# Attention outputs brought into heads' rows by small DMAs and normalised once a batch

### What is the reference?

```python
x = x + tanh(g_xattn) * attention(layernorm(x), ctx_1024, mask)      # 16 heads of 8, 256 queries, 1601 keys, 8 batches
x = x + tanh(g_ffn) * ffn(layernorm(x))                              # 128 -> 512 -> 128, fake-quantised weights + LoRA

# attention
scores = einsum('bhqd,bhkd->bhqk', q, k) / sqrt(8) + mask
ctx = einsum('bhqk,bhkd->bhqd', softmax(scores), v).transpose(0, 2, 1, 3).reshape(8, 256, 128)
return ctx @ Wo + bo
```

### What does the change do?

`v_op` gets eight columns of ones a head in place of one, so that rows 32h+8 to 32h+15 of a unit's output all hold the sum. Eight DMAs a unit, on SyncE's queue, carry the rows of output into `o_num` and the rows of sums into `o_den`, both with 8 rows a head in the order of the heads. Once a batch VectorE takes the reciprocal of `o_den` in place, and a product of the two on GpSimd (on VectorE for the last batch) gives `oT`, which `project_o` reads as before. Both transposes, their copies and the division per unit are gone; the places in `ORDER` change, and `project_o` moves from the batch's first following unit to its second.

```diff
-    MX_STEP, O_STEP, OT_STEP, Y_STEP = 3, 4, 8, 11
+    MX_STEP, INV_STEP, Y_STEP = 3, 2, 8
...
-            if t_ == O_STEP:
-                ORDER.append(("o", g_))
-            if g_ == 0 and t_ == OT_STEP:
-                ORDER.append(("b",))
-            if g_ == 0 and t_ == Y_STEP:
+            if g_ >= 2 and t_ == MX_STEP + 1:
+                ORDER.append(("none", g_))
+            if g_ == 1 and t_ == Y_STEP:
                 ORDER.append(("y",))
...
+            def pack_o(u):
+                par, g = u % 2, u % G
+                sp.wait_ge(o_done, u + 1 + 4)
+                if g == 0:
+                    sp.wait_ge(oT_ready, u // G + 1)
+                for h in range(HG):
+                    rows = slice(HD * (HG * g + h), HD * (HG * g + h + 1))
+                    sp.dma_start(o_num[rows, :], o_raw[32 * h:32 * h + HD, par, :]).then_inc(o_packed[par], 16)
+                    sp.dma_start(o_den[rows, :], o_raw[32 * h + HD:32 * h + 2 * HD, par, :]).then_inc(o_packed[par], 16)
...
                 if u + 1 < G * B:
                     load_max(u + 1)
+                if u:
+                    pack_o(u - 1)
...
+            pack_o(G * B - 1)
...
-                link(nc.gpsimd.memset(v_op[:, lo:hi, :, :, HD:HD + 1], 1.0))
+                link(nc.gpsimd.memset(v_op[:, lo:hi, :, :, HD:2 * HD], 1.0))
...
-            def normalise(u, slot):
-                turned = o_t.rearrange("p (t j r) -> p t j r", t=QT, j=HG)
-                pool.wait_ge(o_ev, u + 1)
-                link(nc.gpsimd.tensor_tensor(o_inv[:, :, :], turned[:, :, :, HD], one_neg[:, :, :], ALU.pow))
...
+            def normalise(n_):
+                pool.wait_ge(o_inv_ready, n_)
+                pool.wait_ge(y_ps, n_)
+                nc.gpsimd.tensor_tensor(oT, o_num, o_den[:, :], ALU.mult).then_inc(oT_ready, 1)
...
                 act.wait_ge(pv_done, KT * (u + 1) + 4)
+                if u > 1:
+                    act.wait_ge(o_packed[par], 16 * 2 * HG * (u // 2))
                 act.activation(o_raw[:, par, :], bank(PV_BANK)[:, 0:S], ACT.Copy).then_inc(o_done, 1)
-            def take_turned(i, g, bank_):
...
-            def take_oT(n_, bank_):
...
+            def invert(n_):
+                for p in range(2):
+                    dve.wait_ge(o_packed[p], 16 * 2 * HG * 2 * n_)
+                ins = nc.vector.reciprocal(o_den[:, :], o_den[:, :])
+                ins.then_inc(o_inv_ready, 1)
...
+                    if g == 1 and t == INV_STEP and i:
+                        invert(i)
...
-            normalise(B * G, G - 1, PV_BANK)
-            take_oT(B, PV_BANK)
+            invert(B)
+            normalise_last()
             take_x(2)
             take_y(B, PV_BANK)
...
-            def turn_o(u, par, bank_):
...
-            def turn_back(n_, bank_):
...
-                    if g == 0 and t == Y_STEP:
+                    if g == 1 and t == Y_STEP:
                         ring_free(("y",), i)
                         project_o(i, ring_bank(("y",)))
...
             def feed_forward():
-                turn_o(B * G, 1, PV_BANK)
                 widen(1)
-                turn_back(B, PV_BANK)
                 turn_x(2)
                 narrow(0)
                 project_o(B, PV_BANK)
```

More of the change, by code:

```diff
@@ L168, in flamingo_block @@
         half_neg = sb("half_neg", [P, B * QT], fp32)
-        one_neg = sb("one_neg", [P, QT, HG], fp32)
         ln_sum = sb("ln_sum", [P, B * QT], fp32)
@@ L217, in flamingo_block @@
         w0 = 0
-        oT = work[:, w0:w0 + S]
+        o_num = work[:, w0:w0 + S]
+        o_den = sb("o_den", [P, S], fp32)
         w0 = w0 + S
@@ L232, in flamingo_block @@
         o_raw = work[:, o_rest:o_rest + 2 * S].rearrange("p (b s) -> p b s", b=2)
-        o_q = work[:, o_rest + 2 * S:o_rest + 2 * S + QT * D].rearrange("p (t d) -> p t d", t=QT)
+        oT = work[:, o_rest + 2 * S:o_rest + 3 * S]
         blT_pj = sb("blT_pj", [RANK, D], fp32)
-        o_inv = sb("o_inv", [P, QT, HG], fp32)
         inv_s = sb("inv_s", [P, 4], fp32)
@@ L331, in flamingo_block @@
         o_done = sem("o_done")
-        o_turned = sem("o_turned")
-        o_norm = sem("o_norm")
-        oT_ps = sem("oT_ps")
+        o_packed = [sem(f"o_packed{p}") for p in range(2)]
+        o_inv_ready = sem("o_inv_ready")
         oT_ready = sem("oT_ready")
@@ L344, in flamingo_block @@
         work_set = sem("work_set")
-        o_ev = sem("o_ev")
         y_ev = sem("y_ev")
@@ L578, in _ @@
             nc.gpsimd.memset(half_neg[:, :], -0.5)
-            nc.gpsimd.memset(one_neg[:, :, :], -1.0)
             link(nc.gpsimd.memset(ones_m[:, :], 0.0))
@@ L585, in _ @@
             nc.gpsimd.memset(x_all[:, 0:QT, :], 0.0).then_inc(work_set, 1)
-            nc.gpsimd.memset(work[:, o_rest:o_rest + 2 * S + QT * D], 1.0).then_inc(work_set, 1)
+            nc.gpsimd.memset(oT, 1.0).then_inc(oT_ready, 1)
             def rstd_x(part):
@@ L693, in unit @@
                 u = G * i + g
-                if g == 1:
+                if g == 2:
                     add_y(i)
@@ L697, in unit @@
                     split_max(u + 1, (g + 1) % 2)
-                normalise(u, (g - 1) % G)
+                if g == 1 and i:
+                    normalise(i)
                 if not (last and g == G - 1):
@@ L849, in take_o @@
                 act.wait_ge(pv_done, KT * (u + 1) + 4)
+                if u > 1:
+                    act.wait_ge(o_packed[par], 16 * 2 * HG * (u // 2))
                 act.activation(o_raw[:, par, :], bank(PV_BANK)[:, 0:S], ACT.Copy).then_inc(o_done, 1)
-            def take_turned(i, g, bank_):
[L855 to L860, removed]
-            def take_oT(n_, bank_):
-                act.wait_ge(oT_ps, n_ + 1)
-                act.activation(oT, bank(bank_)[:, 0:S], ACT.Copy).then_inc(oT_ready, 1)
             def take_y(n_, bank_):
                 act.wait_ge(y_ps, n_ + 1)
-                act.wait_ge(o_norm, G * n_ + 2)
+                if not isinstance(n_, int) or n_:
+                    act.wait_ge(mid_ready, n_)
                 act.activation(o_t, bank(bank_)[:, 0:QT * D], ACT.Copy, scale=tgates[:, 0:1]).then_inc(y_ev, 1)
@@ L881, in unit @@
                         take_o(G * i + g - 1, (g - 1) % 2)
[L882 to L886, removed]
+                    if g == 1 and t == Y_STEP + LOOK:
                         take_y(i, ring_bank(("y",)))
@@ L920, in link @@
                 dve.wait_ge(dve_chain, n[0])
-            for s_, d_ in ((pv_done, 4), (o_done, 4), (out_stored[0], 16), (out_stored[1], 16), (o_norm, 1), (out_ready, 1)):
+            for s_, d_ in ((pv_done, 4), (o_done, 4), (out_stored[0], 16), (out_stored[1], 16), (out_ready, 1)):
                 dve.sem_inc(s_, d_)
@@ L1030, in chunk, with normalise_last @@
                                             AX.X, ALU.max, negate=True).then_inc(mx_ready, 1)
[L1032 to L1044, removed]
+            def invert(n_):
[3 more added lines that the diff above has]
+                ins.then_inc(o_inv_ready, 1)
+            def normalise_last():
+                dve.wait_ge(o_inv_ready, B)
+                dve.wait_ge(y_ps, B)
+                nc.vector.tensor_tensor(oT, o_num, o_den[:, :], ALU.mult).then_inc(oT_ready, 1)
             def take_y(n_, bank_):
@@ L1113, in prepare @@
                     quantise(0, wf_in, wf_r)
-                if t == KT + O_STEP + 2:
+                if t == KT + 6:
                     quantise(1, wp_in, wp_r)
@@ L1253, in _ @@
             pe.wait_ge(consts, 3)
-            pe.wait_ge(work_set, 2)
+            pe.wait_ge(work_set, 1)
             pe.wait_ge(q_ops_set, 2)
@@ L1283, in ring_free @@
                 n = PLACE[what] - RING
-                if isinstance(i, int) and i == B - 1 and ORDER[n] == ("m", G - 1) and n > 0:
+                while ORDER[n][0] == "none" or isinstance(i, int) and i == B - 1 and ORDER[n] == ("m", G - 1) and n > 0:
                     n -= RING
@@ L1289, in ring_free @@
                     pe.wait_ge(exp_done, 2 * (KT * G) * i + 2 * (KT * (G * (n < 0) * -1 + g) + t) + hb + 1)
-                elif was[0] == "o":
-                    pe.wait_ge(o_ev, G * j + was[1] + 1)
                 elif was[0] == "m":
                     pe.wait_ge(mx_ev, G * j + was[1] + 2)
-                elif was[0] == "b":
-                    pe.wait_ge(oT_ready, j + 1)
                 else:
@@ L1431, in prepare @@
                 if t == KT + 9:
-                    pe.wait_ge(o_norm, G * B + 1)
                     turn_x(0)
```

### What did one profiled run look like?

The page is one execution under the profiler, slowest core; times in us unless marked ns, Lnnn a source line. Parts: engine busy times, 40 slices in busy tenths (PEclk is TensorE's granted clock), DMA queues, the critical chain, the costliest instruction groups (busy, mean ns, idle before and its releaser), DMA issues.

```text
span 664.4 us, 17026 instructions
## 1 busy us (share of the span) xinstructions
PE 623.3 (94%) x6822; PEld 269.4 (41%) x6822; DVE 549.0 (83%) x652; ACT 547.2 (82%) x1092; POOL 277.3 (42%) x490
## 2 busy tenths in 40 slices
PE   5979988999999999999999999999999999999998
PEld 4755542333333333333333333333333333333487
DVE  6966766999999999999999999999999999974141
ACT  4745657999999999999999999999999999996453
POOL 3034433584257426642754284438342722270100
PEclk9978997999999999999999999999999999998899
DMA  8999982555554253427243624362524342000001
GB/s 302 304 317 311 312 286 104 108 111 137 129 127 100 52 139 87 100 52 172 55 103 64 168 63 107 60 167 54 117 55 123 56 101 51 3 2 2 1 25 42
DMA packets 47355, 77.53 MB, mean 117 GB/s; under 512 B 9872, under 2 KB 32440, under 8 KB 47275
## 3 DMA queue, kind: packets, MB, share of 16 engines
q1 hardware_dynamic: 45176, 71.35, 40.6%
q10 hardware_dynamic: 2098, 5.06, 2.5%
HBM read 49.54 MB, written 26.53 MB: 115 GB/s over the span
## 4 chain that ended last, share of the span: by engine, by line
PE 62%; DVE 18%; ACT 9%; issue 4%; DMA 4%; SPq 1%; ACTq 0%; POOL 0%; POOLq 0%; DVEq 0%
PE ps L1343 23%; DVE mx_part L1022 16%; PE ps L1325 13%; PE ps L1277 12%; ACT pt L879 8%; PE ps L1185 2%; PE ps L1193 2%; PE ps L1383 2%; PE ps L1396 2%; DMA k_scr<-pt 1%; PE ps L1302 1%; DMA bv_col<-in_L_xattn_bv 1%; PE ps L1176 1%; DMA k_op<-ext_sb 1%; DMA mx_scr<-mx_bf 1%
## 5 line engine op out<-in xcount | busy, mean ns | idle before, releaser
L1022 DVE TENSOR_REDUCE mx_part<-ps 128x2 f32<-128x800 f32 (+1 forms) x512 | 482.2, 987 | 52.3 <-PE ps L1277 41.8
L879 ACT ACTIVATE pt<-ps 128x512 f32<-128x512 f32 (+1 forms) x832 | 451.9, 596 | 52.9 <-PE ps L1325 39.6
L1343 PE MATMUL ps<-pt,v_op 128*32 128x256 f32 (+1 forms) x3328 | 269.1, 395 | 7.8 <-issue 7.8
L1277 PE MATMUL ps<-k_op,q_ops 54*128 54x400 bf16 (+1 forms) x1024 | 174.7, 338 | 1.9 <-DMA k_op<-ext_sb 1.9
L1325 PE MATMUL ps<-q_ops,k_op 54*128 54x256 bf16 (+1 forms) x1664 | 164.4, 276 | 6.4 <-ACT pt L879 2.0
L1343 PEld LDWEIGHTS ps<-pt,v_op 128*32 128x32 f32 (+1 forms) x3328 | 66.9, 108 | 101.8 <-ACT pt L879 51.7
L1277 PEld LDWEIGHTS ps<-k_op,q_ops 54*128 54x128 bf16 x1024 | 49.5, 93 | 123.4 <-issue 62.5
L1325 PEld LDWEIGHTS ps<-q_ops,k_op 54*128 54x128 bf16 (+1 forms) x1664 | 57.2, 96 | 103.0 <-ACT pt L879 82.3
L634 POOL CAST mx_bf<-mx_t 8x128 bf16<-8x128 f32 x32 | 9.0, 281 | 188.6 <-ACT mx_t L845 177.3
L656 POOL TENSOR_TENSOR o_inv<-work,one_neg 128x8 f32<-128x8 f32 x32 | 52.7, 1646 | 20.4 <-ACT work L860 17.6
L603 POOL CAST k_pool<-k_pool 128x1601 bf16<-128x1601 f32 x7 | 10.7, 1522 | 53.0 <-DMA k_pool<-k_scr 46.4
(11 more groups left out here) (164 smaller groups left out, 442.0 us busy)
## 6 DMA issues: line engine op xcount, KB each, us to landing
k_scr<-k_pool SPq DMA_DIRECT2D x24, 400.2 KB, 5.7
k_op<-k_scr SPq DMA_DIRECT2D x64, 150.1 KB
k_op<-k_scr SPq DMA_DIRECT2D x64, 100.1 KB
v_scr<-v_op SPq DMA_DIRECT2D x8, 768.0 KB
q_ops<-q_scr SPq DMA_DIRECT2D x128, 48.0 KB
v_in<-v_scr SPq DMA_DIRECT2D x8, 768.0 KB
k_pool<-k_scr SPq DMA_DIRECT2D x7, 800.5 KB, 7.6
work<-in_ctx ACTq DMA_DIRECT2D x6, 768.0 KB
```

The source lines that it names most:

```text
L879: act.activation(pt[0:r, slot, hb * BANK:(hb + 1) * BANK], bank(step_bank(g, t, hb))[0:r, :], ACT.Exp).then_inc(exp_done, 1)
L1022: nc.vector.tensor_reduce(mx_part[:, g % 2, :, pr, qt, n], ps[:, 2 * (c % 2):2 * (c % 2) + 2, 0:hi - lo], AX.X, ALU.max).then_inc(s1_done, 1)
L1277: m = nc.tensor.matmul(outs[hb], q1_op[half(hb, 0, KR), slot, pr, qt * P:(qt + 1) * P], kv_k[half(hb, 0, KR), slot, pr, lo:hi], start=(arm ...
L1343: m = nc.tensor.matmul(bank(PV_BANK)[32 * h:32 * h + 32, 0:S], v_op[0:r, g, t, h, :], pt[0:r, (KT * g + t) % 4, (h % 2) * BANK + (h // 2) ...
```

### What were the times without the change?

| | before |
|---|---|
| median of 3 runs | 669.23 us (665.12 to 669.6) |
| the profiled execution's own time | 666.16 us |
| its span | 664.4 us |
| PE busy | 623.3 us, 94% |
| DVE busy | 549.0 us, 83% |
| ACT busy | 547.2 us, 82% |
| POOL busy | 277.3 us, 42% |
| chain that ended last | PE 62%, DVE 18%, ACT 9%, issue 4%, DMA 4% |
| SyncE's queue, for L472 (the next unit's loads, on ScalarE's copy) | 77.4 us of waiting in 15 units, from 300 to 550 us |

### Faster or slower?

New time over old: 1.0562, so slower.

| | before | after |
|---|---|---|
| median | 668.42 us | 707.65 us (702.34 to 715.05) |
| ratio, 95% interval | | 1.0562 [1.0512, 1.0613] |
| span of the profiled execution | 664.4 us | 707.8 us |
| PE, DVE, ACT, POOL busy | 623.3, 549.0, 547.2, 277.3 us | 629.4, 559.1, 537.3, 221.6 us |
| chain that ended last | PE 62%, DVE 18%, ACT 9%, DMA 4%, SyncE's queue 1% | PE 43%, DMA 16%, SyncE's queue 15%, DVE 8%, ACT 7% |

What follows compares the result with a forecast made beforehand. TensorE was taken to set the pace, with VectorE and ScalarE close behind. From 669 us, minus 10 for removed work, plus 2, came 661 us, between 652 and 669; chances 0.57 faster by over 1%, 0.32 within 1%, 0.11 slower.

Steps and rivals of the forecast that it cites:

- Eight transfers a unit were taken as harmless: SyncE's eight small transfers, issued after the unit's maxima are sent and needed one or two units later, got no cost among units.
- The strongest way to the other side: 256 extra transfers share SyncE's queue with maxima and keys; second sweep waits 0.7 us a unit, 678 us; slower got 0.11.
- TensorE sets the pace of the units: Between 106 and 600 us: TensorE busy 96.6% of a 16.0 us unit, VectorE 94.2% and ScalarE 92.1% close behind.
- the removed 17 us: TensorE's transposes of unit outputs and batch results: 0.57 us a unit over about 30 units, the ceiling of the gain.
- A reciprocal of 128x256 takes half a microsecond: VectorE, once a batch: estimated from a 0.49 us operation of that shape; seven, 3 us at most, take back 1 to 2.
- the 10 us of the forecast: Gain among the units: half to two thirds of TensorE's 17 us ceiling, as engines hand banks to one another.
- At the end the new path is even or 1 to 2 us longer: Last output copy to projection, 4.4 us before: eight transfers, a reciprocal and a product take the place of TensorE's work.

### Why was the prediction wrong?

The forecast was 661 us. The main cause of the measured 707.65 us (5.6% slower) is the time that SyncE needs to issue the eight small transfers of each unit (four heads of one batch): 0.62 us each, 5.3 us together, in a queue that had about 5 us a unit to spare. Once a batch they stand ahead of the store and load of the next keys; GpSimd, which splits those keys into bf16 parts before it splits the next unit's maxima and which had a margin of 0.72 to 1.55 us there, waits for them 90.7 us instead of 46.4 in all, and TensorE waits in turn. Where no keys are split, the maxima's own transfers are issued late. Seven units take 19.5 to 24.8 us instead of 15.85: 43.8 us too much, of which some 21 are waits of TensorE, while in six of the seven its clock fell as well, to 0.79 to 0.92 on the mean of the unit. With the transfers added to the kernel before the time was 707.05 us; with one transfer of the same 64 KB a unit in place of eight it was 669.13 us, the time of before. Issued behind the keys instead of ahead of them the eight still took 687.21 us: about half of the loss is the place. The other half was not taken apart; two units of 22.67 and 21.39 us, where SyncE issued without a gap, are part of it.

Point by point:

- *Eight transfers a unit were taken as harmless, since what they bring is needed only one or two units later.* This is the step that failed. When the data are needed was rightly read; that the issuing queue serves others in order was not priced. The price could be read beforehand: by line, SyncE's issues among the units took 0.27 to 1.08 us at the median in the trace before, and its wait ahead of the units' loads was 77.4 us in 15.6 units.
- *The strongest way to the other side was this queue, with the second sweep late by 0.7 us in each unit and 678 us.* The queue was right, its size and its path were not: the loss is not spread over the units but falls into seven of them, 43.8 us together, and in five of these it comes through GpSimd's wait for the keys to the projection, in two through the maxima to the second sweep.
- *TensorE sets the pace of the units, and half to two thirds of the removed 17 us would be gained.* Wrong. With the transposes of the units left out of the kernel before, the time was 667.91 us, ratio 0.9981 [0.9947, 1.0015], and the units kept their 15.85 us: a wait of 0.44 us for ScalarE's exponential took the transposes' place. A busy share of 96.6% contains work that fills a wait. What the change did save lies elsewhere: the unit that held a batch's transposes and its projection fell from 16.96 to 15.47 us, 1.49 us in each of seven batches. That these 10.4 us are near the 10 us of the forecast is chance. How much of them is the transposes and how much the projection, which moved to the next unit, was not separated.
- *A reciprocal of 128x256 takes half a microsecond, and seven take back 1 to 2 us.* The term was mis-sized: it takes 1742 ns, four times the 426 ns of VectorE's product of the same shape. In the change as it is this hides in the stalls (705.56 us without it, measured once), but with one transfer a unit the kernel took 669.13 us with reciprocals and 661.82 us with a copy in their place, so they would have eaten the gain. That 661.82 is the forecast's number is chance too: it belongs to a kernel with one transfer and no reciprocal. The Trainium skill, "VectorE: DVE Perf Modes", section "First, the fixed hardware budget", says that the reciprocal is an iterative division with a repeat count of 8 where a sum needs one slice; the longer time of this trace fits that, though not by a factor of eight.
- *At the end the new path is even or 1 to 2 us longer.* It is 9.2 us instead of 4.4: 5.0 us of issues, 1.8 us until the last lands, 1.8 us of reciprocal and 0.4 us of product, and TensorE, whose work beside them is shorter, waits 4.88 us for it.

The Trainium skill, "DMA: Bandwidth & Descriptors", section "Issuing engines are not separate DMA queues", says that starting DMAs on several engines saves only the issuing sequencer's time, "which is usually small relative to the DMA itself". In this trace 0.62 us of issue stood against 1.79 us from the last issue to the landing, and the sum was not small: eight of them were 5.3 us of a 15.85 us unit. The Trainium skill, "Perfetto Trace Analysis", section "What 'DMA-bound' means", names an issuing sequencer that is solid DMA slices as one of the things a kernel can be bound on. The trace agrees for single stretches only: from 397.83 to 406.65 us SyncE issued with no gap over 0.1 us, from the first of the eight transfers to the load of the keys. Between 300 and 550 us as a whole it still waited 79.6 us, 151.8 us before the change.

What stays open: what sets the 15.85 us of a unit that does not stall was not shown, as neither TensorE's transposes nor ScalarE's and GpSimd's work on the output moved it; the opening before the units, 2.7 us longer after the change, was not followed; and the residue of the kernel with the transfers behind the keys was read from its chain but not taken apart by a run.

### What carries over to other kernels?

Count a DMA twice, as bytes in the queue and as issue time on the engine that issues it, and set the second against that engine's free time and against what stands behind it in program order, above all the load that some in-order engine waits for with a small margin. An engine at 96% busy is not thereby the pace: compare the length of a repeated unit with and without an operation, or look whether another engine's wait ends right behind it, before its time is put into the sum. Price an operation by its own kind, not by its shape.

### What did the runs show of the hardware?

The issue of an 8-row, 8 KB transfer from SBUF to SBUF held SyncE for 624 ns by the median, and that of a 64-row, 64 KB one for 467 to 490 ns: the fewer rows took longer, and why was not isolated. The reciprocal of 128x256 took 1742 ns:

```profile
L1028 DVE RECIPROCAL o_den<-o_den x8: 1742/1742/1754, 201.6 to 675.9; 128x256 f32<-128x256 f32 x8
```

And stalls cost more than their own length. After TensorE had waited 5.87 us in the kernel with the change, its granted clock was 0.50 from 176 to 182 us, and eight matmuls of the product with the values (`multiply_v`) took 1.08 us instead of 0.64. From 170 to 240 us the granted clock was 1.00 before and 0.88 after, a stretch in which TensorE was busy 57.47 of 70 us instead of 67.50; over the span `multiply_v`'s matmuls took 403 ns on the mean instead of 395, and TensorE's busy time grew from 623.3 to 629.4 us although work was taken from it.
